# The values product on 33 columns per head instead of 96

## What was changed

The product streams and writes only the head's own 33 columns. The pad behind the last head's values goes, with the GpSimd memset that cleared it, and the count that the first wait for the constants uses is one lower. The loads of `att` as weights, the number of products and all waits are as they were.

```diff
     VW = DH + 1
-    PVW = 96
+
...
-            v_rows = sb("v_rows", [P, TB, HEADS * VW + PVW - VW])
-            v_tok = v_rows[:, :, 0:HEADS * VW].rearrange("p t (h w) -> p t h w", w=VW)
+            v_rows = sb("v_rows", [P, TB, HEADS * VW])
+            v_tok = v_rows[:].rearrange("p t (h w) -> p t h w", w=VW)
...
-            P_IDENT, P_ZEROS, P_CONSTS, P_VONES, P_EYE = 2, 3, 7, 9, 9 + KC
+            P_IDENT, P_ZEROS, P_CONSTS, P_VONES, P_EYE = 2, 3, 7, 8, 8 + KC
...
-                pc.inc(pool.memset(v_rows[:, :, HEADS * VW:], 0.0))
+
                 pc.inc(pool.memset(v_tok[:, :, :, DH:VW], 1.0))
...
                             o = t * L + j * VW
-                            mm = pe.matmul(b_pv[:, o:o + PVW], att[:, h % 4, k * SEQ + t * P:k * SEQ + (t + 1) * P],
-                                           v_rows[:, k, h * VW:h * VW + PVW], start=k == 0, stop=k == TB - 1)
+                            mm = pe.matmul(b_pv[:, o:o + VW], att[:, h % 4, k * SEQ + t * P:k * SEQ + (t + 1) * P],
+                                           v_tok[:, k, h, :], start=k == 0, stop=k == TB - 1)
```

## The program it belongs to

```python
logits = jnp.einsum('bhqd,bhkd->bhqk', q, k) * d ** (-0.5)
attn = jax.nn.softmax(logits, axis=-1)
o = jnp.einsum('bhqk,bhkd->bhqd', attn, v)
o = jnp.swapaxes(o, 1, 2).reshape(b, n, dim)
return o + o @ W_out
```

## The kernel as it stood

| what | before |
|---|---|
| time, median of 3 runs | 834.66 us (834.18 to 836.57) |
| time of the profiled execution | 831.24 us |
| its span | 829.5 us |
| TensorE matmul busy (share of the span) | 737.3 us (89%) |
| TensorE weight load busy | 651.9 us (79%) |
| VectorE, ScalarE, GpSimd busy | 508.1, 357.0, 211.8 us |
| values product: matmuls busy, records, mean | 135.3 us, 1024, 277 ns |
| values product: weight loads busy, records, mean | 128.3 us, 1024, 196 ns |
| mean granted TensorE clock | 0.967 of full speed |

### One profiled run, no edit

How to read it: one execution, slowest core, us unless ns; L and a number is a source line. 1 busy time by engine, 2 the same in 40 slices (tenths; PEclk the granted TensorE clock), 3 DMA queues, 4 the chain that set the end, 5 groups by cost and what they waited for, 6 DMA issues and landing times. The chain is left out here.

```text
span 829.5 us, 14633 instructions
## 1 busy us (share of the span) xinstructions
PE 737.3 (89%) x4969; PEld 651.9 (79%) x4969; DVE 508.1 (61%) x1216; ACT 357.0 (43%) x680; POOL 211.8 (26%) x216
## 2 busy tenths in 40 slices
PE   5869399999899899889989899788787999999998
PEld 1748388788788788779789788677687989999965
DVE  2849526765765775675685685654744444555686
ACT  3743165435445445435435445343443344444411
POOL 0212003422522612611621523002200111170340
PEclk9869789999999999999999999899999899999999
DMA  7733915915825734733842741593547687541143
GB/s 293 249 77 77 377 42 149 272 38 153 257 93 146 248 109 109 255 109 86 248 137 70 233 143 49 125 333 134 186 155 247 226 268 259 192 141 60 53 149 117
DMA packets 77296, 138.18 MB, mean 167 GB/s; under 512 B 11666, under 2 KB 47915, under 8 KB 74291
## 3 DMA queue, kind: packets, MB, share of 16 engines
q1 hardware_dynamic: 59282, 95.18, 36.2%
q0 software_dynamic: 6096, 28.32, 10.2%
q10 hardware_dynamic: 11856, 13.90, 6.1%
HBM read 62.37 MB, written 49.82 MB: 135 GB/s over the span
## 5 line engine op out<-in xcount | busy, mean ns | idle before, releaser
L1056 PE MATMUL ps_pv<-v_rows,att 128*128 128x96 f32 x1024 | 135.3, 277 | 19.6 <-ACT att L608 19.2
L1056 PEld LDWEIGHTS ps_pv<-v_rows,att 128*128 128x128 f32 x1024 | 128.3, 196 | 21.7 <-ACT att L608 14.6
L826 DVE TENSOR_REDUCE rowmax<-ps_s 128x2 f32<-128x512 f32 x128 | 88.1, 690 | 61.5 <-PE ps_s L1008 60.4
L608 ACT ACTIVATE att<-ps_a 128x512 f32<-128x512 f32 x128 | 76.1, 595 | 89.0 <-PE ps_a L1036 88.8
L514 POOL TENSOR_TENSOR passage<-half_src,passage 128x512 fp32r<-128x512 f32 x44 | 56.6, 1292 | 156.4 <-ACT passage L614 156.4
L951 PE MATMUL ps_mm<-early,xt_or_ght 128*128 128x512 f32 x172 | 77.1, 449 | 14.5 <-ACT qkraw L574 5.9
L1466 DVE CAST hid_hi<-hid_f 128x256 fp32r<-128x256 f32 x118 | 35.9, 305 | 73.6 <-ACT hid_f L1394 72.8
L1036 PE MATMUL ps_a<-stacks 100*128 100x256 f32 x256 | 60.1, 317 | 14.5 <-DVE stacks L876 7.1
L169 POOL DMA_INDIRECT slots_scratch<-gh_tok,slot_idx x32 | 31.7, 991 | 146.9 <-DVE slot_idx L161 139.6
L952 PE MATMUL ps_mm<-early,xt_or_ght 128*128 128x512 f32 x172 | 69.2, 402 | 0.0
L953 PE MATMUL ps_mm<-early,xt_or_ght 128*128 128x512 f32 x172 | 68.9, 400 | 0.0
(11 more groups left out here) (358 smaller groups left out, 1837.0 us busy)
## 6 DMA issues: line engine op xcount, KB each, us to landing
split_scratch<-passage SPq DMA_DIRECT2D x44, 512.0 KB, 3.6
stacks<-group_T SPq DMA_DIRECT2D x256, 64.0 KB, 2.2
half_src<-in_e_w SPq DMA_DIRECT2D x40, 256.0 KB, 4.4
ring_late<-split_scratch POOLq DMA_DIRECT2D x9, 1024.0 KB, 5.2
stacks<-group_T ACTq DMA_DIRECT2D x128, 64.0 KB, 2.3
early<-split_scratch POOLq DMA_DIRECT2D x7, 1024.0 KB, 5.3
y_scratch<-gh_tok SPq DMA_DIRECT2D x1, 6400.0 KB
early<-split_scratch SPq DMA_DIRECT2D x6, 1024.0 KB, 13.1
```

The costliest lines, as they stand in the source:

```text
L608: act.activation(att[:, h % 4, :], b_a[h % 2][:], ACT.Exp).then_inc(a_exp, 1)
L826: dve.tensor_reduce(rowmax[:, (h // HG) % 2, :, h % HG], b_s[h % 2][:].rearrange("p (t k) -> p t k", t=TB), AX.X, ALU.max).then_inc(v_max, 1)
L1056: mm = pe.matmul(b_pv[:, o:o + PVW], att[:, h % 4, k * SEQ + t * P:k * SEQ + (t + 1) * P], v_rows[:, k, h * VW:h * VW + PVW], start=k == 0 ...
```

## Measured

The edit cost 7.5% of the run time.

The change makes the kernel slower: 900.5 us (median of 6 runs, 891.91 to 916.09) against 835.62 us before (831.99 to 837.12), a ratio of 1.0749 with a 95% interval of 1.0685 to 1.0812. The profiled execution took 903.36 us, with a span of 901.6 us; before it was 831.24 and 829.5. The work is the same but for one memset, 14,632 instructions instead of 14,633. TensorE's mean granted clock fell from 0.967 to 0.865.

A forecast was written before the change was run, and what follows sets the result against it. TensorE was taken to set the attention's pace, with weight loads limiting the values product. A falling clock loses 20 to 28 us over eight blocks, less 0 to 5 us saved, about 22 us more: 856 us, range 829 to 885.

The forecast's parts named there:

- The direction and the cause: Values product in attention: narrower streaming lowers TensorE's granted clock, about 22 us more in all; slower given 0.66.
- Weight loads as the limit: Values product: a 128-column load takes near 107 ns, so the 96 columns, 81 ns, already stream in its shadow.
- The saving of 0 to 5 us: Values product: at most 5 to 10 ns on each of 1024 records, and the drain after a group's last head.
- The way to a faster kernel: Values product: clock holds, loads don't limit; 1024 records save about 45 ns each, about half hidden: 812 us; faster 0.15.
- eight loads in 0.57 us: Transposes: 128-column loads about 61 ns apart, 8 columns behind each, suggesting that loads are not the limit.
- The failed step: Last seven heads of each block, without projections: 5 to 7 us at 1.2 GHz, half lost; 20 to 28 us in eight blocks.

## Review

### Why the prediction was wrong

**The direction and the cause were right.** The prediction said that narrowing the stream saves nothing, and that the time is lost because the granted clock falls when the values product streams less. The main cause of the outcome is that clock: a mean of 0.967 of 2.4 GHz before and 0.865 after, with about 177 us of the attention at 1.2 GHz while TensorE worked. With the 33 columns streamed three times over, the pad and its memset still gone, the kernel took 834.24 us, a ratio of 0.9999 to before, and the mean clock was 0.957 to 0.967; with the pad kept and only the product narrowed it took 897.32 us.

**Weight loads as the limit: right.** The prediction read from loads of 8 and of 128 columns that a load takes about 107 ns and covers 81 ns of streaming. After the change eight records took 0.98 us, with 96 columns 1.03 us, and at the full clock the scores follow 0.81 and 0.82 us after a head's product has begun. The saving of 0 to 5 us was next to 0.

**The way to a faster kernel was wrong.** The prediction's rival had the clock hold and took eight loads in 0.57 us, in transposes, as a sign that the product could come down to 61 ns per record. The clock fell, and at the full clock the product stayed at 113 ns.

**The failed step: where the clock falls and how long it stays low.** The prediction put the fall in the last heads of each block alone, the seven without projections of the next block between their products, for 5 to 7 us, at a cost of 20 to 28 us in eight blocks. Five of the eight blocks come near it: they lost 2.2 to 6.9 us, 21.7 together, where it had counted 2.5 to 3.5 each, and from the second block on their low stretches lasted 9 to 15 us. The other three had stretches of 42, 42 and 49 us at 1.2 GHz, which the prediction had no term for, and lost 48.5 us. Two of these began beside projections, in the first nine heads, after waits of 1.84 and 1.24 us for the DMA of a stack (the operand of the scores). The timeline of the kernel after, at the second:

```profile
514.19 0.51 PE L1008 MATMUL ps_s<-stacks 96*128 96x256 f32 x2 [1.24 <-DMA stacks<-group_T]
514.54 0.98 PE L1056 MATMUL ps_pv<-v_rows,att 128*128 128x33 f32 x8
515.35 0.65 PE L951 MATMUL ps_mm<-early,xt_or_ght 128*128 128x512 f32 x1
515.80 0.63 PE L952 MATMUL ps_mm<-early,xt_or_ght 128*128 128x512 f32 x1
```

A projection's matmul takes 0.63 us from then on instead of 0.39. When the 33 columns were streamed three times over, a wait of 1.13 us at the same kind of place left the clock full. The third was in the last block, which has no projections between its products at all. There the clock fell within 3 us of a wait of 1.05 us in both kernels, for some 7 us before and some 48 us after. With 96 columns for the last seven heads only, 28.1 us of the loss stayed; with 96 for the first nine heads only, 36.4 us. So the last heads, on which the prediction built its whole sum, bear a little over half, and the first heads, for which it had no loss, roughly the rest.

**What it overlooked.** It took for granted that the clock comes back soon. Once low, the narrow product did not bring it back: the kernel after ran 42 us on end at 1.2 GHz, projections of 512 columns included, almost to the block's end. With 96 columns it came back: in the last block of the kernel before after some 7 us (a head's product took 1.85 us, then 1.55, then 1.03), and with 96 columns for the first nine heads only, after 3.4 us, where it had fallen behind a wait of 1.54 us beside projections.

The Trainium skill, page "TensorE: Matmul & The Clock Gate", section "What's actually happening", has the clock at either 1.2 or 2.4 GHz, by how busy TensorE has been. The trace agrees on the two levels, 0.50 and 1.00; it shows the low one with the matmul records busy for 4.00 of 4.00 us, so the busy time in the profile doesn't say which level is granted.

What stays open is which blocks have a long stretch. It is not fixed by the kernel: with the pad kept and only the product narrowed, the profiled execution had long stretches in the second, third, fourth and last block, instead of the fourth, seventh and last. In the first three they followed waits for a stack of 0.59, 0.82 and 1.34 us, but waits of 0.72 and 0.62 us in the next two blocks left the clock full. No run took these waits away.

### What to carry to other kernels

In this kernel the weight loads set the pace of the product, and the columns streamed in their shadow were free in time but held up TensorE's clock, so cutting them cost more than it could ever save: 96 columns instead of 33 were worth 65 of 900 us. That is worth a look wherever a narrow product stands behind full weight loads. Before narrowing a product, read the distance between its records at the full clock; if it doesn't follow the columns, there is nothing to win. After a trial, read the granted clock by stretches and not only its mean. A high busy share of matmuls is no sign of a full clock.

### What the runs showed of the hardware

- The low clock holds on. With 64 columns the first seven blocks ended within 3.6 us of their times before, but in the last block the clock, once fallen at about 527 us, stayed at 1.2 GHz for some 54 us, at 8.68 to 9.86 us busy of 10; with 96 columns it fell at about 526 us and was back at 533 us. A mean clock of 0.93 was thus one long stretch, not many small ones.
- A wait that is harmless with one width costs with another: 0.65 us with 96 columns left 1.00, 0.60 us at the same place with 33 ended in 0.50. With 33 columns in the last seven heads only, the clock fell after this wait, 0.59 to 0.60 us, in each of blocks 2 to 7; with 64 columns throughout, after 0.62 us, in none.
- At the full clock, loads of 128 columns were about 61 ns apart in f32 transposes of 8 rows with 8 columns behind them, and 113 ns apart in the f32 product with 33 or 96. The cost of a load in these transposes did not carry over to the product.
